# A third convolution buffer, another order of matmuls and of DMA issues, and row shifts computed on GpSimd

**Trace summary.** One profiled execution on the slowest core, in us unless ns is written; L12 is line 12 of the kernel. 1 busy time (PEld: TensorE's weight loads), 2 busy tenths in 40 slices (PEclk: granted clock), 3 DMA queues, 4 the chain that ended last, 5 costly groups with the idle time before them and its releaser, 6 DMA issues.

```text
span 83.7 us, 1500 instructions
## 1 busy us (share of the span) xinstructions
PE 71.9 (86%) x489; PEld 59.3 (71%) x489; DVE 69.0 (82%) x181; ACT 46.3 (55%) x115; POOL 55.1 (66%) x72
## 2 busy tenths in 40 slices
PE   4928829999964999999999989999999999999810
PEld 3705507887923867796889879878989899989700
DVE  0258899996998999999999999999699886468570
ACT  2402572059827959358486627852648786658400
POOL 4606990897260999989989992399923779258330
PEclk9999999999999999999999999999999999999998
DMA  0598306999999500000000000010100002101103
GB/s 24 120 313 293 143 12 211 344 398 382 336 332 331 186 1 0 0 0 4 0 8 4 0 0 0 0 53 10 63 8 0 4 0 81 52 0 63 63 0 125
DMA packets 7288, 8.29 MB, mean 99 GB/s; under 512 B 976, under 2 KB 6384, under 8 KB 7280
## 3 DMA queue, kind: packets, MB, share of 16 engines
q1 hardware_dynamic: 6928, 8.03, 29.2%
q10 hardware_dynamic: 288, 0.14, 0.6%
q0 software_dynamic: 64, 0.02, 0.1%
HBM read 7.12 MB, written 1.07 MB: 98 GB/s over the span
## 4 chain that ended last, share of the span: by engine, by line
PE 53%; DMA 14%; DVE 12%; POOL 7%; issue 5%; ACT 3%; ACTq 0%; SPq 0%; POOLq 0%
PE gate_up L919 17%; PE down L935 9%; DMA wg_int<-wg_t 7%; PE turn L882 7%; DMA x_sb<-x 5%; PE conv L901 4%; PE conv L919 4%; PE conv L903 4%; PE conv L902 4%; POOL h_lo L225 3%; DVE shift_q L619 2%; POOL rstd_q L305 2%; PE turn L866 2%; DMA taps_pad<-taps_sb 2%; DVE terms L661 2%
## 5 line engine op out<-in xcount | busy, mean ns | idle before, releaser
L919 PE MATMUL gate_up<-f_parts,wgu 128*128 128x256 f16 x144 | 19.1, 273 | 0.0
L315 POOL TENSOR_TENSOR products<-k_ext 128x512 f32<-128x512 f32 x14 | 18.0, 1293 | 0.0
L225 POOL TENSOR_TENSOR h_lo<-hidden,h_hi 128x256 fp32r<-128x256 f32 x18 | 13.5, 759 | 4.0 <-ACT h_hi L457 3.9
L919 PEld LDWEIGHTS gate_up<-f_parts,wgu 128*128 128x128 f16 x144 | 13.4, 98 | 2.3 <-issue 0.3
L452 ACT ACTIVATE gate_act<-gate_up,sg_sb 128x256 f32<-128x256 f32 (+1 forms) x20 | 9.4, 472 | 8.7 <-PE gate_up L919 8.2
L901 PE MATMUL conv<-products,toeplitz 128*128 128x288 f32 x32 | 11.0, 425 | 3.3 <-DVE terms L668 1.6
L935 PE MATMUL down<-wd,h_hi 128*128 128x256 f32 x40 | 11.9, 322 | 0.4 <-POOL h_lo L225 0.4
L661 DVE TENSOR_TENSOR terms<-conv,q_ext 128x512 f32<-128x512 f32 x16 | 10.9, 681 | 0.6 <-issue 0.6
L676 DVE SCALAR_TENSOR_TENSOR hidden<-gate_up,su_sb,gate_act 128x256 f32<-128x256 f32 (+1 forms) x20 | 9.6, 482 | 1.9 <-ACT gate_act L452 1.4
L882 PE MATMUL turn<-ident,terms 128*128 128x128 f32 x80 | 10.1, 274 | 0.6 <-DVE f_parts L647 0.3
L305 POOL TENSOR_TENSOR rstd_q<-variance_q,minus_half 128x1 f32<-128x1 f32 x8 | 4.9, 613 | 8.6 <-DVE variance_q L614 8.5
(11 more groups left out here) (58 smaller groups left out, 132.4 us busy)
## 6 DMA issues: line engine op xcount, KB each, us to landing
toeplitz<-taps_pad SPq DMA_DIRECT2D x3, 512.0 KB, 8.2
k_ext<-ctx_ext SPq DMA_DIRECT2D x3, 384.0 KB, 6.4
out<-x_sb SPq DMA_DIRECT2D x8, 128.0 KB, 1.7
wg_int<-wg_t SPq DMA_DIRECT2D x1, 704.0 KB, 6.2
wu_int<-wu_t SPq DMA_DIRECT2D x1, 704.0 KB, 7.5
wd_int<-wd_t SPq DMA_DIRECT2D x1, 640.0 KB, 7.7
x_sb<-x SPq DMA_DIRECT2D x1, 512.0 KB, 8.4
toeplitz<-taps SPq DMA_DIRECT2D x2, 128.0 KB, 3.9
```

Source lines behind the costliest of these rows:

```text
L225: eng.tensor_tensor(low_of(i, t), hidden[up_lanes(t), i % 2, t, :], high_of(i, t), ALU.subtract).then_inc(done, 1)
L315: nc.gpsimd.tensor_tensor(view(products[:, n:n + 1], GROUP, [[MADE, HALVES], [GROUP, 4], [1, GROUP]]), view(k, 0, [[EXT * B, HALVES], [0, ...
L919: done = nc.tensor.matmul(bank_of(i, t)[:, n, :], wgu[:, c, column:column + P], f_parts[:, i % 2, part, c, :], start=(c == 0 and part == 0 ...
```

**Old kernel.**

| | us |
|---|---|
| median of 2 runs | 85.57 (85.26 to 85.89) |
| the profiled execution, device time | 85.52 |
| its span, first to last instruction | 83.7 |
| first convolution starts on PE | 6.44 |
| last matmul starts | 79.44 |
| TensorE clock granted over the span | 0.996 |

**Reference program.**

```
x = x + attention(k = ctx, v = ctx, q = layernorm(x))
    kv[i,j]  = k[i] * v[j]                      # per head, per position
    y        = causal convolution of kv with the head's 256 taps (+ D * kv)
    out[j]   = sum over i of y[i,j] * q[i]
x = x + ffn(layernorm(x))
    gate = silu((wq_gate - 128) * s_gate), up = (wq_up - 128) * s_up     # 704 hidden units
    ffn  = ((wq_down - 128) * s_down) applied to gate * up
```

**Modification.**

1. PSUM: conv has three buffers of two banks; the two banks of `gate_up` are gone, and the chunks that used them use the halves of conv[2]. Heads take the buffers by a list: in threes up to head 8, then 0 and 1 alternately. The first two chunks of the feed-forward part wait for the terms of head 8.
2. `convolve(n)` is split: `convolve_across(n)` has the matmul with `across`, and waits for products, the loaded matrix and the buffer; `convolve_within(n)` has the two with `within`, and only it waits for `direct(n)`.
3. The shifts of both layer norms go from DVE to POOL, each straight behind its power: 16 instructions of 128x1, as a tensor_scalar with two multiplications.
4. ACT's queue issues the matrices of heads 0 to 3 and x of tile 0 (matrix 0, x 0, `skip_all`, matrix 1, matrices 2 and 3); SP's has k and x. s_down is issued ahead of the down weights.
5. DVE adds D to the taps (`add_skip_to_taps`) before the statistics of tile 1.
6. The lists of all engines are in another order. Of note: PE does `convolve_across(1)` ahead of `turn_q(0)`, and `turn_q(2)` and `convolve(4)` ahead of `sum_terms(0)`; POOL does pairs 8 to 10 around `merge_front(2)`; the six-chunk blocks start and end in other places.
7. In the last block the down products of the two row halves have separate accumulations (the second in the bank `turn`) and separate signals, so that `scale_out(3, 0)` can begin before the second half is done.

```diff
+BUFFER = [0, 1, 2, 0, 1, 2, 0, 1, 2, 0, 1, 0, 1, 0, 1, 0]
-        conv = [... (f"conv{n}", [P, 2 * BANK], F32)) for n in range(2)]
+        conv = [... (f"conv{n}", [P, 2 * BANK], F32)) for n in range(3)]
-        gate_up = [... (f"gate_up{n}", [P, 2, ROWS], F32)) for n in range(2)]
         def bank_of(i, t):
+            n, half = divmod(t, 2) if i == LAST and t < 4 else (2, t % 2)
+            return conv[n][:, half * BANK:(half + 1) * BANK].rearrange("p (n l) -> p n l", n=2)
+        def heads_until(buffer, n):
+            return max([h + 1 for h in range(n) if BUFFER[h] == buffer], default=0)
...
             load_k(0, 1, k_loaded[0])
-            load_direct(0, 1, direct_loaded[0])
             load_k(1, 2, k_loaded[1])
-            load_direct(1, 2, direct_loaded[1])
             load_x(1, 2, x_loaded[1])
             load_k(2, 4, k_loaded[2])
-            load_direct(2, 4, direct_loaded[2])
             load_x(2, 4, x_loaded[2])
             load_k(4, 8, k_loaded[3])
             sp.wait_ge(taps_ready, 1)
...
             def root_q(t):
                 wait(pool, q_variance, t + 1)
                 nc.gpsimd.tensor_tensor(rstd_q[:, t:t + 1], variance_q[:, t:t + 1], minus_half[:, :],
                                         ALU.pow).then_inc(q_rstd, 1)
+                wait(pool, q_rstd, t + 1)
+                nc.gpsimd.tensor_scalar(shift_q[:, t:t + 1], moments_q[:, t, 0:1], rstd_q[:, t:t + 1], -1.0,
+                                        ALU.mult, ALU.mult).then_inc(q_shift, 1)
...
+            load_direct(0, 1, direct_loaded[0])
+            act.dma_start(x_sb[:, 0, :], x[0:P, :]).then_inc(x_loaded[0], 16)
             act.dma_start(skip_all[:, :], ...).then_inc(skip_loaded, 16)
-            act.dma_start(x_sb[:, 0, :], x[0:P, :]).then_inc(x_loaded[0], 16)
+            load_direct(1, 2, direct_loaded[1])
+            load_direct(2, 4, direct_loaded[2])
...
+            def convolve_across(n):
                 # waits for products as before
+                    pe.wait_ge(direct_loaded[min(n, 2)], 16)
...
+                wait(pe, terms_ready, heads_until(BUFFER[n], n))
+                nc.tensor.matmul(conv[BUFFER[n]][:, BANK:BANK + COLS], toeplitz[:, n, P:L], products[:, n, 0:COLS],
+                                 start=True, stop=False)
+            def convolve_within(n):
+                if n < DIRECT:
+                    pe.wait_ge(direct_ready, n + 1)
+                ... the two matmuls with within, the second one signals conv_done
...
             fill(turn[:, 0:2 * P], 17)
-            convolve(0)
+            convolve_across(0)
+            convolve_within(0)
+            convolve_across(1)
             pe.wait_ge(ident_ready, 1)
             turn_q(0, q_ready, 0)
-            convolve(1)
+            convolve_within(1)
+            convolve_across(2)
+            convolve_within(2)
             turn_q(1, q_ready, 1)
-            convolve(2)
-            convolve(3)
-            sum_terms(0, q_ready, 2)
+            convolve_across(3)
+            convolve_within(3)
+            turn_q(2, q_ready, 2)
             convolve(4)
-            turn_q(2, x1_ready, 1)
+            sum_terms(0, q_ready, 3)
             convolve(5)
-            sum_terms(1, q_ready, 3)
+            sum_terms(1, x1_ready, 1)
...
             downs(3, 2)
-            downs(3, 3)
-            downs(3, 4)
-            downs(3, 5)
+            downs_last(3, 0)
+            downs_last(4, 0)
+            downs_last(3, 1)
+            downs_last(5, 0)
+            downs_last(4, 1)
+            downs_last(5, 1)
```

More of the change, by code:

```diff
@@ L226, in subtract_high, with add_on_dve, add_count, merge_front @@
                               ALU.subtract).then_inc(done, 1)
+        def add_on_dve(i, r):
+            return i == LAST and r == 1
+        def add_count(i, r):
+            mine = add_on_dve(i, r)
+            return sum(add_on_dve(j, u) == mine for j in range(i + 1) for u in range(2) if (j, u) <= (i, r))
+        def merge_front(eng, t):
+            z = terms[:, t % 2, :]
+            even = view(z, 0, [[TERMS, HALVES], [2 * P, 2], [1, P]])
+            odd = view(z, P, [[TERMS, HALVES], [2 * P, 2], [1, P]])
+            wait(eng, terms_ready, TILE_HEADS * (t + 1))
+            eng.tensor_tensor(even, even, odd, ALU.add).then_inc(merged, 1)
         def merge_back(eng, t):
@@ L234, in merge_back, with merge_last @@
             eng.tensor_tensor(even, even, odd, ALU.add).then_inc(back_merged, 1)
+        def merge_last(eng, t):
+            z = terms[:, t % 2, :]
+            first = view(z, 0, [[TERMS, HALVES], [BACK, 2], [1, P]])
+            second = view(z, 2 * P, [[TERMS, HALVES], [BACK + 2 * SPARE, 2], [1, P]])
+            wait(eng, merged, t + 1 - UNMERGED)
+            wait(eng, back_merged, t + 1 - UNMERGED)
+            eng.tensor_tensor(first, first, second, ALU.add).then_inc(all_merged, 1)
         def add_ffn(eng, i, r, done):
@@ L410, in _, with load_direct @@
         def _(act):
+            def load_direct(first, last, done):
+                src = bass.AP(taps.tensor, first * (P + L) + 1, [[1, P], [P + L, last - first], [1, L]])
+                act.dma_start(toeplitz[:, first:last, :], src).then_inc(done, 16)
             def squares(n):
@@ L908, in gates @@
                     wait(pe, f_ready, BLOCK_TILES * (i + 1))
[L909 removed]
+                if chunk(i, t) < 2:
+                    wait(pe, terms_ready, heads_until(2, H))
+                elif i < LAST:
                     wait(pe, hidden_ready, chunk(i, t) - 1)
@@ L931, in downs, with down_rows, downs_last @@
                     wait(pe, out_scaled, 2 * i)
+            def down_rows(i, t, r):
                 parts = (high_of(i, t), low_of(i, t)) if t < FULL else (h_tail[:, i % 2, :],)
[L933 to L938 removed]
+                for n, part in enumerate(parts):
+                    own = t == 0 and n == 0 and (i == LAST or r == 0)
+                    done = nc.tensor.matmul(down_of(i, r), part[:, r * P:(r + 1) * P], wd[:, t, :],
+                                            start=own, stop=(t == FULL), skip_group_check=True)
+                return done
+            def downs(i, t):
+                wait_for_parts(i, t)
+                down_rows(i, t, 0)
+                done = down_rows(i, t, 1)
+                if t == FULL:
+                    done.then_inc(block_down, 1)
+            def downs_last(t, r):
+                wait_for_parts(LAST, t)
+                done = down_rows(LAST, t, r)
+                if t == FULL:
+                    done.then_inc(last_down, 1)
             def fill(bank, count):
```

392 lines of the change are left out of this document (178 added, 214 removed).

**Outcome.** The edit saved 3.6% of the run time.

The changed kernel takes 82.13 us (median of 11 runs, 81.99 to 83.01) beside 85.21 for the kernel before (10 runs, 85.0 to 85.89): a ratio of 0.964, interval 0.961 to 0.968. The profiled execution took 82.22 with a span of 80.4, so 3.3 us less span. The forecast was 82.4, with a range from 80.7 to 84.5. In this document a median is of all runs of a kernel, while a ratio and its interval leave out runs that are over 1.5% above the fastest of the same kernel.

The account below looks back on a forecast made before the run. Bound: PE holes before 26.35 us; DVE, later POOL, nearly full to 48.6; PE from 57 to 70. Terms -2.8 - 1.2 + 1.0 - 0.1 = -3.1 from 85.52 gave 82.4 us, range 80.7 to 84.5.

Parts of the forecast that it names:

- The first stretch: Start to the end of convolve(3): over at about 12.9 us instead of about 15.7, so -2.8 us.
- a late x behind a matrix: Sign of being wrong: in the new order the first loads land later, x of tile 0 behind a matrix.
- The taps and loads: Taps' store and the loads behind it: 2.0 us sooner, taken between 0 and 2.8.
- The bound from below: Limit on the taps' step: the store goes out behind the initial loads, the last landing at about 9 us.
- Convolutions 4 to 7: PE through convolve(7): over at 23.9 us instead of 28.1, -4.0 in position, 1.2 more than the first stretch.
- To the first gates: From convolution 7 to gates(0, 0): start at 31.4 us against 34.36, -3.0, giving 1.0 back to a load.
- The shifts on POOL: 16 shifts moved from DVE: 0.24 us each on POOL, costing nothing up to 0.34 us.
- The middle: From the first gates on: DVE relieved by 3.4 us to follow sooner, PE's 1.3 us of holes left, 0.
- The end: Last block: scale_out(3, 0) starts sooner and adds overlap less, -0.1 us, between 0 and -0.4.
- The loads did not stay: Rival: loads stay where they are, k of heads 12 to 15 landing at 28.1; 84.3 us, chance 0.13.
- DVE did not stay the bound: Rival: DVE stays the middle's bound, other DVE instructions taking over the hold-ups; gain about 1.7, 83.8 us, chance 0.11.
- POOL did not cost time: Rival: POOL becomes the bound at 1.00 us a shift, costing 4.6 us; 87.0 us, chance 0.05.

Follow-up runs that it names:

- the second profile of the changed kernel: The changed kernel run once more, unedited, as the measure for the kernels run beside it: 82.28 us, ratio 0.958 to the kernel before.
- the one-input form: Kernel before with the 16 shifts left on DVE but written as tensor_scalar, one SBUF tensor instead of two: 84.10 us, ratio 0.980.
- the merge kernel: Changed kernel with POOL's tile 2 merge and tile 4 power before head 9's products, ACT's evict_q(4) and norm_f(0) before its k wait: 82.93 us, ratio 0.961.
- the kernel of the fourth group: Changed kernel with the tile 2 merge order above, plus the merge of tile 3 ahead of POOL's products of head 11: 83.21 us, ratio 0.977.

**Where the prediction was right and where it was not, step by step.**

*The first stretch*, forecast -2.8: measured -2.0, mis-sized. I had the statistics of tile 0 at 5.36; they came at 5.74, the anti-diagonal addition of head 0 came 0.5 us later, and all that is timed by the first norm moved with it. The prediction named a late x behind a matrix as a sign of being wrong, but the place in the queue is not shown to be the cause: with the issues of the kernel before, the statistics came anywhere from 5.30 to 5.90 (five profiles), with the new ones from 5.61 to 6.04 (eight). `direct(2)`, forecast for 9.1, waited for its matrix until 9.69, which cost nothing, as DVE then waited for `q_ext`. The third buffer did what was said: no wait for terms at head 2, against 1.22 us in the kernel with two.

*The taps and loads*, forecast 2.0 sooner: 1.7 at the queue, 1.5 at k of heads 8 to 11, 0.9 at k of heads 12 to 15 (in the second profile of the changed kernel it is there by 26.7). Put further back than it was, this step costs 1.5 us; alone in the old lists it gives 0.6. The bound from below, that the store queues behind the initial loads, was the right thing to look for: it took 2.2 us to land instead of 1.5. The Trainium skill ("DMA: Bandwidth & Descriptors", Rules for kernel authors) says that more queues bring issue time and no bandwidth; the profile with the issues put back agrees: last wait at 75.66 against 75.68.

*Convolutions 4 to 7*, forecast over at 23.9: 24.3. They began 0.8 us later than forecast (14.67 for 13.9) and made half of it good.

*To the first gates*, forecast -3.0: measured -2.1. PE itself was not what was late: it waited 0.79 us for POOL at 25.26. Of the miss 0.5 is k of heads 8 to 11, there at 21.0 and not at 20.5, and 0.4 is POOL's two products, 2.96 instead of 2.58 us beside DVE's merge.

*The shifts on POOL*, forecast 0.24 us each: 0.26. The bound by the two sizes of POOL's other work was good.

*The middle*, forecast 0: measured -1.05, mis-sized, and this is the step with most to learn. I had priced the relief of DVE as what lets it follow, and left PE's holes in place. With nothing but the shifts moved the same stretch is 0.94 shorter (43.56 against 44.50; 43.75 with the one-input form), so most of this is DVE's relief. PE's idle time in the stretch falls from 0.95 to 0.62 us; the rest is in matmuls that follow each other closer, where no row names what had held them. And 0.24 of it is a slip in the sum: the two matmuls that moved behind the last wait were charged to the end and not taken off here. More than that, I had counted the shifts as a helper of the third buffer and the loads. The runs turn this round: alone the shifts give a ratio of 0.968 and the taps 0.993; taken out of the changed kernel, the third buffer costs some 0.8 us in the profile and the second queue nothing that the profile shows. The parts overlap, so these do not add up.

*The end*, forecast -0.1: measured -0.12.

The sum came out 0.2 us from the measured one because two misses of about 1 us, ahead of the first gates and in the middle, cancel. That is luck.

*The rivals.* The loads did not stay. DVE did not stay the bound, with 61.0 us busy in all; the hold-ups did pass on in part, 1.6 of 8.2 us in the kernel that has only the shifts moved. POOL did not cost time at 0.26 us a shift, but it is what is full from 21 to 33 us now, and the merge kernel, with first gates 0.6 us sooner and the same end, agrees with its being the bound there.

The Trainium skill ("GPSIMD Engine Reference", specifications) names DVE instructions with two SBUF inputs as what contends with GpSimd; the pair of 1.22 and 0.21 us for one and the same shift agrees with it.

What stays open: whether the rest of the shifts' gain on POOL over the one-input form on DVE (0.980 to 0.968) is the shorter way to the norm or DVE's remaining 3.2 us. No run parts the two. The new order of the lists, the split of the convolution and the separate signals of the last block never ran by themselves, so what each is worth is not shown. Nor is what the second queue is worth in timed runs.

**What to carry to other kernels.**

When a tiny instruction's mean is several times its minimum, look at what the other engine does in that very time: here 16 instructions of one column cost 8.2 us, and one operand moved from tensor to scalar made it 3.2. Price such an instruction by what stands behind it in its engine's list, not by its own length. And try each part of a compound change by itself, alone and taken out, before naming its cause: the part that looked like a helper gives most of the gain alone.

**What the runs showed of the hardware that I had not expected.**

A DVE instruction with two SBUF tensors of one column lasts until POOL's 128x512 instruction ends (1.22 us), with one tensor and a scalar operand in SBUF 0.21 us beside the same work. The reverse is there too, and what decides is which began first: POOL's merge, begun at 31.15 behind DVE's at 31.01, takes 1.72 us; begun at 31.11 ahead of DVE's at 31.77, it takes 1.27, and DVE's takes 1.16 instead of 0.72. After a stretch in which PE was busy for 1.11 of 3.00 us, the granted clock was 0.51 for 3.5 us, which cost a convolution 1.4 us. At the start of a kernel, too, matmuls run at either pace whatever the edit: in the profile of the kernel with the taps early alone the first pairs take 1.06 and 1.16 us and the granted clock is 0.54 from 7 to 10 us, in the kernel before the first takes 0.72 at 1.00, and in the kernel of the fourth group they take 1.33 though the clock reads 1.00. And the landing of the first loads moves by up to 0.8 us between executions: k of head 0 was used at 4.23 in the first profile of the changed kernel and at 5.07 in the second.
